# Token-tile order in the second feed-forward layer, and norm 3 of the first tile ahead of the maxima's split

## The chip, the core and the metric

The kernel runs on one core of a Trainium2 chip. The metric is the device time of one launch in microseconds (us), lower is better. Engines are named as in the profile: PE is the matrix engine (TensorE), DVE the vector engine, ACT the scalar engine, POOL GpSimd, SP the queue that issues most DMAs.

## The reference

The input has 8 batches of 256 tokens with 512 features. Four residual layers follow one another, each fed by a layer norm:

```
x = x + cross_attention(layernorm(x), ctx)        # 32 query heads, 8 key/value groups of 16
x = x + (silu(n @ w1q.T) * (n @ w3q.T)) @ w2q.T   # n = layernorm(x); ternary weights, 1365 hidden
x = x + softmax(n.T @ ctx / sqrt(512)) over rows, applied to ctx   # n = layernorm(x) ("norm 3")
x = x + top-4-of-32 experts(layernorm(x))         # 192 hidden features per expert
```

The first line's scores need the maximum of every row; the kernel calls them "maxima". The second line's last product, by `w2q`, is the second feed-forward layer, "down" below.

## The kernel before

Dense part and expert part run one after the other. The dense part (up to about 1115 us) goes in nine steps b = -1 ... 7, each a stage of a software pipeline: step b does the feed-forward, the channel attention and the routing of batch b ("back"), the attention of batch c = b + 1, and the query and key projections of batch d = b + 2. So steps 0 to 5 hold all of it, step 6 has no d, step 7 only the back part, step -1 no back part. A batch is two token tiles (tt = 0, 1) of 128 tokens.

There is no scheduler: each engine's instructions stand in the order of the source, and engines meet at counting semaphores (`s["..."]`). An instruction that waits holds back all that stands behind it on its engine.

Around the change the order in a step is:

- **PE** (`step`, L811): the first feed-forward products (L880), between them score products of batch c (`scores_a`, L773), whose row maxima DVE takes (`reduce_a`, L1063). Then down (L891 to L902): the activations stand in two halves, HI and LO (a 16-bit high part and a 16-bit rest), in `g16`; 11 hidden tiles by 2 halves by 2 token tiles are 44 matmuls (L896), with the last ten units of `scores_a` between them. Token tile tt adds into PSUM bank 4 + tt, and its last product signals `down_ready`. Each HI product waits once for ACT's `g_hi`, each LO product for POOL's `g_lo`. Then `turn_maxima` (L780), `turn_front` (L732), `keys_values` (24 + 12 products of L723), `queries` (48 of L723), which waits for `f_lo`, and `channel_scores` (L843), which waits for both tiles' `rows_hi`.
- **DVE** (`step`, L1081): the last `reduce_a`; `split_maxima` (L1074 to L1078, waits for `m_turned`); `front_low` (L1042, signals `f_lo`); then `add_and_norm` for norm 3 (LN3): for each token tile an addition out of PSUM (L1105, waits for `down_ready`), statistics (L1006, L1007), `var_eps` (L1008), and the normalisation (L1011, waits for `rstd_ready`). Then `queries_low` and `split_keys_values`.
- **POOL** (`step`, L495): computes `rstd` from `var_eps` for each token tile (`deviations`, L447). It also gets the experts' weights ready, in pieces called chunks (`split_chunk`: L468, L470, L474), eight a step, each once its DMA has landed. Ahead of norm 3's `deviations` stand `g_lo` of the last hidden pair (L508), then chunks 2 and 3 (`SPLIT_AT`, L276).
- **ACT** (`step`, L595): `front_high`, `rows_high` of tile 0 (L608), `queries_high` of (0, 1), `rows_high` of tile 1, `queries_high` of (2, 3), `exchange_chunk` of chunk 4.
- **SP** (L384): `stack_maxima` sends the split maxima to DRAM (L378) and back into `q_stack` (L381); PE's `scores_b` waits for that.

Of the kernel before, what the change touches and what calls it, by code (L numbers as in the profile page):

```python
# [26 lines left out]
TT = SEQ // P  # L27
# [33 lines left out]
HI, LO = 0, 1  # L61
# [6 lines left out]
def pair_width(hp):  # L68

    return min(2, HT - 2 * hp) * SEQ  # L70
# [57 lines left out]
def dense_layers(nc, dense, sb, sem, bank, ident, ident16, ones16, member_sum,  # L128
# [48 lines left out]
    s = {n: sem(n) for n in names}  # L177
# [86 lines left out]
    LN2, LN3, LN4 = range(3)  # L264
# [6 lines left out]
    A_IN_DOWN = ((1, 4, 7, 10), (3, 6, 9), (2, 6), (2,))  # L271
# [8 lines left out]
    def a_in_up(hp, product):  # L280

        first = sum(sum(n) for h, n in A_IN_UP.items() if h < hp) + sum(A_IN_UP[hp][:product])
        return range(first, first + A_IN_UP[hp][product])
# [34 lines left out]
    def parts(b):  # L318

        if not isinstance(b, int):  # L320
            return True, True, True, True
        return b >= 0, b + 1 < BATCH, b + 2 < BATCH, b + 3 < BATCH
# [394 lines left out]
    def _(pe):  # L717
# [47 lines left out]
        def scores_a(c, units):  # L765

            for u in units:
                g, half, qt = u // 4, u // 2 % 2, u % 2
                if u >= 2:
                    pe.wait_ge(s["a_reduced"], c * UNITS_A + u - 1)  # L770
                for r in range(2):
                    h = HPG * g + 2 * half + r
                    last = pe.matmul(bank[:, 6 + u % 2, r * SEQ:(r + 1) * SEQ],  # L773
                                     q_stack[0:ROWS_A, h, qt * P:(qt + 1) * P],
                                     k_stack[0:ROWS_A, g, :], start=True, stop=True)
                last.then_inc(s["a_ready"], 1)
# [34 lines left out]
        def step(b):  # L811
            back, c_too, d_too, e_too = parts(b)
# [54 lines left out]
            if back:  # L867
                pe.wait_ge(s["hi_ready"], b * 6 + 4)
                for hp in range(HPAIRS):
                    if hp >= 2:  # L870
                        pe.wait_ge(s["g_ready"], b * HPAIRS + hp - 1)
                    for which, (w, signal) in enumerate(((w1t, "up1_ready"), (w3t, "up3_ready"))):
                        alike = pair_width(hp) // SEQ
                        for a in range(alike):
                            h0 = (2 * hp + a) * P
                            for part in (HI, LO):
                                if hp == 0 and part == LO:
                                    pe.wait_ge(s["lo_ready"], b * 6 + 4)
                                for ft in range(FT):
                                    last = pe.matmul(bank[:, 2 * (hp % 2) + which, a * SEQ:(a + 1) * SEQ],  # L880
                                                     w[:, ft, h0:h0 + P], xT16[:, part, ft, :],
                                                     start=(ft == 0 and part == HI), stop=(ft == FT - 1 and part == LO))
                            if a == alike - 1:
                                last.then_inc(s[signal], 1)
                            if c_too:
                                scores_a(c, a_in_up(hp, which * alike + a))
                unit = A_UP
                if not (isinstance(b, int) and b == 0):

                    pe.wait_ge(s["slots_ready"], b)  # L890
                for part, ready in ((HI, "g_hi"), (LO, "g_lo")):  # L891
                    for tt in range(TT):
                        for ht in range(HT):
                            if tt == 0:
                                pe.wait_ge(s[ready], b * HPAIRS + ht // 2 + 1)
                            last = pe.matmul(bank[:, 4 + tt, :], g16[:, part, ht, tt * P:(tt + 1) * P], w2t[:, ht, :],  # L896
                                             start=(ht == 0 and part == HI), stop=(ht == HT - 1 and part == LO))
                            if part == LO and ht == HT - 1:
                                last.then_inc(s["down_ready"], 1)
                            if c_too and ht in A_IN_DOWN[TT * part + tt]:  # L900
                                scores_a(c, range(unit, unit + 1))
                                unit += 1  # L902
            else:
                scores_a(c, range(UNITS_A))
# [90 lines left out]
        turn_front(0)  # L995
        queries(0)
        all_steps(pe, step)

    @block.vector
    def _(dve):  # L1000
# [4 lines left out]
        def normalise(dst, src, tt, stats, moments, var_eps, rstd, asked, given, n, steps):  # L1005
            steps.then(dve.bn_stats(stats[:, tt], src[:, tt]), alone=True)  # L1006
            steps.then(dve.bn_aggr(moments[:, tt], stats[:, tt]))  # L1007
            dve.tensor_scalar(var_eps[:, tt:tt + 1], moments[:, tt, 1:2], EPS, None, ALU.add).then_inc(s[asked], 1)  # L1008

            dve.wait_ge(s[given], n + 1)  # L1010
            return dve.tensor_scalar(dst[:, tt], src[:, tt], moments[:, tt, 0:1], rstd[:, tt:tt + 1],  # L1011
                                     ALU.subtract, ALU.mult)
# [42 lines left out]
        def reduce_a(c, units):  # L1055
            for u in units:
                g, half, qt = u // 4, u // 2 % 2, u % 2
                h = HPG * g + 2 * half
                dve.wait_ge(s["a_ready"], c * UNITS_A + u + 1)
                dve.memset(reduce_started[:, u % 2:u % 2 + 1], 0.0)  # L1060
                for r in range(2):

                    last = dve.tensor_tensor_reduce(  # L1063
                        out=biased_scores[:, 2 * (u % 2) + r], in0=bank[:, 6 + u % 2, r * SEQ:(r + 1) * SEQ],
                        in1=mask_q[:, qt, :], scale=1.0, scalar=LEAST, op0=ALU.add, op1=ALU.max,
                        accum_out=row_max[:, qt, h + r:h + r + 1])
                last.then_inc(s["a_reduced"], 1)

        def split_maxima(c):

            steps = Chain(dve, s["m_step"], 3, c)
            dve.wait_ge(s["m_turned"], c + 1)
            turned = bank[0:TT * HEADS, 6, 0:P]
            steps.then(dve.tensor_scalar(m16[:, 0], turned, -1.0, None, ALU.mult))  # L1074
            steps.then(dve.scalar_tensor_tensor(out=m_rest[:], in0=turned, scalar=-1.0, in1=m16[:, 0],
                                                op0=ALU.mult, op1=ALU.subtract))
            steps.then(dve.tensor_copy(m16[:, 1], m_rest[:]))
            dve.tensor_tensor(m16[:, 2], m_rest[:], m16[:, 1], ALU.subtract).then_inc(s["m_split"], 1)  # L1078
            steps.end()

        def step(b):  # L1081
            back, c_too, d_too, e_too = parts(b)
            c, d, e = b + 1, b + 2, b + 3

            def add_and_norm(batch, ln, add):


                steps = Chain(dve, s["ln_step"], 3 * TT, batch * 3 + ln)
                for tt in range(TT):
                    steps.then(add(tt))  # L1090
                    normalise(xn, res, tt, stats, moments, var_eps, rstd, "stats_ready", "rstd_ready",
                              batch * 3 * TT + ln * TT + tt, steps).then_inc(s["xn_ready"], 1)
                steps.end()
# [50 lines left out]
            else:  # L1144
                reduce_a(c, range(UNITS_A))

            if c_too:
                split_maxima(c)
            if d_too:
                front_low(d)  # L1150
            if back:
                add_and_norm(b, LN3, add_ffn)
            if d_too:
                queries_low(d)
                split_keys_values(d)
            if back:
                steps = Chain(dve, s["ch_step"], 2 * FT, b)
                for first in (0, 2):
# [6 lines left out]
                    for et in (first, first + 1):  # L1165
# [3 lines left out]
                                          ALU.mult).then_inc(s["p_ready"], 1)  # L1169
                steps.end()  # L1170
                add_and_norm(b, LN4, add_channels)
                low_part(b, T_ROUTER, 4)

                steps = Chain(dve, s["route_step"], 8, b)
# [31 lines left out]
            if c_too:  # L1206
                steps = Chain(dve, s["o_step"], 4, c)
# [27 lines left out]
            if back:  # L1235
                steps = Chain(dve, s["slot_step"], 3, b)
# [25 lines left out]
        context_high(1)  # L1262
        front_norm(1)
        all_steps(dve, step)


# [633 lines left out]
```

## Time and profile before

| | us |
|---|---|
| median of 3 runs (1566.56 to 1572.15) | 1568.2 |
| the profiled execution's own time | 1573.42 |
| its span, first to last instruction | 1571.7 |

The rows below are of the profiled execution and count from its span's start. A timeline row gives the start, the duration, engine, line, operation, output and inputs, how many instructions were merged, and in brackets how long the engine had been idle and what released it.

### The profile page before, as it was taken

The page shows a single profiled execution, that of the slowest core. Times are in us where ns is not written, and L with a number is a line of the kernel's source. Part 1 is how long each engine was busy: PE and PEld are TensorE (multiplying, and loading weights), DVE is VectorE, ACT ScalarE, POOL GpSimd, SP SyncE. Part 2 cuts the span into 40 slices and gives each one's busy share as a digit, 9 for nine tenths or more (in the row PEclk, how much of TensorE's full clock was granted, in tenths as well). Part 3 has the DMA queues.
Part 4 walks back from the last instruction along what each step waited for, and adds up shares of the span by engine and source line. Part 5 has one row for each costly group of instructions (what it writes and reads, how often), then busy time and mean ns, then how long its engine had stood idle before and what let it go on. Part 6 is the DMA issues. An engine that isn't in the chain of part 4 may idle for free. (4 is left out here: it accounts for less than half of the span.)

```text
span 1571.7 us, 26680 instructions
## 1 busy us (share of the span) xinstructions
PE 1178.9 (75%) x7838; PEld 687.6 (44%) x7839; DVE 893.7 (57%) x3185; ACT 461.1 (29%) x813; POOL 761.3 (48%) x939
## 2 busy tenths in 40 slices
PE   0348799779599699689789797674098899999980
PEld 0214463453364364365365363341055455555550
DVE  8652585765675575675676574525244455545542
ACT  5004226116116115214314314312032333333330
POOL 2510275474574484575575484486323434544440
PEclk9958899889899799899889898887599999999995
DMA  8160624834844853753753852445699999877769
GB/s 320 51 127 20 164 97 135 247 121 131 222 156 133 203 174 103 185 201 107 179 195 111 203 182 84 154 156 196 234 382 353 278 301 229 151 136 128 133 106 327
DMA packets 137191, 279.64 MB, mean 178 GB/s; under 512 B 15117, under 2 KB 50645, under 8 KB 136602
## 3 DMA queue, kind: packets, MB, share of 16 engines
q1 hardware_dynamic: 73738, 120.97, 26.3%
q10 hardware_dynamic: 44304, 115.09, 22.0%
q0 software_dynamic: 19072, 42.68, 13.7%
q8 instruction: 32, 0.52, 0.1%
q14 instruction: 45, 0.37, 0.1%
HBM read 174.75 MB, written 117.32 MB: 186 GB/s over the span
## 5 line engine op out<-in xcount | busy, mean ns | idle before, releaser
L1656 PE MATMUL bank<-ring,xT 128*128 x1140 | 219.2, 329 | 17.7 <-issue 15.1
L1063 DVE CUSTOM_DVE_ANT_0 probs<-bank,mask_q 128x256 f16<-128x256 f32 x512 | 189.2, 419 | 43.6 <-issue 41.2
L474 POOL TENSOR_TENSOR w_out<-w_raw,w_out 128x512 f16<-128x512 f32 (+1 forms) x192 | 190.1, 1017 | 5.2
L1577 POOL DMA_INDIRECT acc_dram<-y,index x95 | 148.4, 1562 | 30.7 <-issue 21.8
L773 PE MATMUL bank<-k_stack,q_stack 65*128 65x256 f16 x512 | 112.5, 306 | 63.6 <-DVE row_max L1063 41.7
L1656 PEld LDWEIGHTS bank<-ring,xT 128*128 128x128 f16 x1140 | 107.7, 98 | 101.5 <-issue 59.2
L567 ACT ACTIVATE probs<-bank 128x1024 f32<-128x1024 f32 x128 | 127.8, 1024 | 74.3 <-PE bank L795 74.1
L1576 POOL TENSOR_TENSOR last_nothing<-ones 1x1 f16<-1x1 f16 x95 | 19.0, 200 | 212.7 <-ACT y L1608 114.9
L1687 PE MATMUL bank<-ring,hT 128*128 x475 | 118.4, 380 | 0.5 <-DVE hT L1820 0.5
L880 PE MATMUL bank<-xT,w1t 128*128 128x256 f16 x704 | 109.3, 309 | 10.1 <-ACT xT L603 6.2
L792 PE MATMUL bank<-mask_k,ident 128*128 128x512 f16 x256 | 101.1, 395 | 6.9 <-ACT probs L567 4.9
L880 PE MATMUL bank<-xT,w3t 128*128 128x256 f16 x704 | 105.1, 301 | 0.0
L795 PE MATMUL bank<-q_stack,k_stack 68*128 68x512 f16 x256 | 100.4, 392 | 0.0
L773 PEld LDWEIGHTS bank<-k_stack,q_stack 65*128 65x128 f16 x512 | 47.3, 105 | 112.2 <-DVE row_max L1063 73.7
L470 POOL CAST w_out<-w_raw 128x512 f16<-128x512 f32 (+1 forms) x192 | 96.2, 532 | 0.0
L1820 DVE COPY hT<-bank 128x384 f16<-128x384 f16 x95 | 34.0, 358 | 104.7 <-PE bank L1677 103.7
L447 POOL TENSOR_TENSOR rstd<-var_eps,neg_half 128x1 f32<-128x1 f32 x48 | 26.7, 556 | 134.9 <-DVE var_eps L1008 134.8
L627 ACT ACTIVATE shared<-bank,half_s 128x512 f32<-128x512 f32 (+1 forms) x48 | 31.3, 652 | 204.2 <-PE bank L880 204.2
L880 PEld LDWEIGHTS bank<-xT,w1t 128*128 128x128 f16 x704 | 75.9, 110 | 31.6 <-ACT xT L603 5.7
L896 PE MATMUL bank<-w2t,shared 128*128 128x512 f16 x352 | 89.6, 381 | 0.0
L1608 ACT ACTIVATE y<-bank,gain 128x512 f32<-128x512 f32 x95 | 65.3, 687 | 73.7 <-DMA acc_dram<-y,index 42.6
L732 PE MATMUL bank<-ident,xn 128*128 128x128 f32 x192 | 34.1, 316 | 66.2 <-DVE xn L1011 47.1
(239 smaller groups left out, 2243.6 us busy)
## 6 DMA issues: line engine op xcount, KB each, us to landing
w_dram<-w_out ACTq DMA_DIRECT2D x66, 640.0 KB
ring<-w_dram SPq DMA_DIRECT2D x32, 1280.0 KB, 10.9
x_rows<-xs_dram ACTq DMA_DIRECT2D x95, 264.0 KB, 4.5
w_raw<-gu ACTq DMA_DIRECT2D x64, 384.0 KB, 5.2
xs_dram<-zeros_dram SPq DMA_DIRECT2D x8, 1056.0 KB, 15.0
q_stack<-q_dram SPq DMA_DIRECT2D x32, 256.0 KB, 8.3
w_raw<-da ACTq DMA_DIRECT2D x32, 256.0 KB, 6.0
w_raw<-db ACTq DMA_DIRECT2D x64, 128.0 KB
```

The costliest lines, as they stand in the source:

```text
L470: ins = pool.tensor_copy(dst, src)
L474: ins = pool.tensor_tensor(dst, src, high, ALU.subtract)
L567: act.activation(probs[:, u % PROBS], bank[:, 2 * (u % 2):2 * (u % 2) + 2, :].rearrange("p a n -> p (a n)"), ACT.Exp, scale=1.0 / 4.0).the ...
L773: last = pe.matmul(bank[:, 6 + u % 2, r * SEQ:(r + 1) * SEQ], q_stack[0:ROWS_A, h, qt * P:(qt + 1) * P], k_stack[0:ROWS_A, g, :], start=Tr ...
L792: pe.matmul(out.rearrange("p (a n) -> p a n", a=2), ident16[:], mask_k[:, kt, :].unsqueeze(1).to_broadcast([P, 2, SEQ]), start=True, stop= ...
L795: last = pe.matmul(out, k_stack[0:ROWS_B, g, kt * P:(kt + 1) * P], q_stack[0:ROWS_B, h:h + 2, :].rearrange("k h q -> k (h q)"), start=Fals ...
L880: last = pe.matmul(bank[:, 2 * (hp % 2) + which, a * SEQ:(a + 1) * SEQ], w[:, ft, h0:h0 + P], xT16[:, part, ft, :], start=(ft == 0 and par ...
L896: last = pe.matmul(bank[:, 4 + tt, :], g16[:, part, ht, tt * P:(tt + 1) * P], w2t[:, ht, :], start=(ht == 0 and part == HI), stop=(ht == H ...
L1063: last = dve.tensor_tensor_reduce(out=biased_scores[:, 2 * (u % 2) + r], in0=bank[:, 6 + u % 2, r * SEQ:(r + 1) * SEQ], in1=mask_q[:, qt, ...
L1577: pool.indirect_dma_start(out=acc_dram[u % 2], out_offset=bass.IndirectOffsetOnAxis(ap=index[:, u], axis=0), in_=y32[:, u % XBUFS, :], in_ ...
L1656: last = pe.matmul(bank[:, 2 + u % 2, 0:GU], xT[:, u % XBUFS, lp, ft, :], columns(slot, ft // 2, rp, ft % 2 * GU, GU), start=(ft == 0 and ...
L1687: last = pe.matmul(bank[:, 6 + u % 2, :], hT[:, u % 2, left_, :], columns(slot, half, part, 2 * GU, DM), start=(j == 0), stop=(j == len(pr ...
```

## The change

In down, the loop over token tiles goes outside the loop over the halves: tile 0 gets HI and LO, then tile 1. In the DVE's order, norm 3 of tile 0 goes ahead of `split_maxima` and `front_low`, and that of tile 1 stays where both were. No instruction is added or taken away. `Chain` objects, which count the semaphore `ln_step`, are now made per token tile, with the same values as before.

```diff
@@ PE, step
-                for part, ready in ((HI, "g_hi"), (LO, "g_lo")):
-                    for tt in range(TT):
+                for tt in range(TT):
+                    for part, ready in ((HI, "g_hi"), (LO, "g_lo")):
                         for ht in range(HT):
                             if tt == 0:
                                 pe.wait_ge(s[ready], b * HPAIRS + ht // 2 + 1)
...
-                            if c_too and ht in A_IN_DOWN[TT * part + tt]:
+                            if c_too and ht in A_IN_DOWN[TT * tt + part]:
@@ DVE, step
-            def add_and_norm(batch, ln, add):
+            def add_and_norm(batch, ln, add, part=0):
...
-                steps = Chain(dve, s["ln_step"], 3 * TT, batch * 3 + ln)
-                for tt in range(TT):
+                steps = Chain(dve, s["ln_step"], 3, (batch * 3 + ln) * TT + (part == 2))
+                for tt in range(TT) if part == 0 else (part - 1,):
+                    if steps.n == 3:
+                        steps.end()
+                        steps = Chain(dve, s["ln_step"], 3, (batch * 3 + ln) * TT + tt)
...
+            if back:
+                add_and_norm(b, LN3, add_ffn, 1)
             if c_too:
                 split_maxima(c)
             if d_too:
                 front_low(d)
             if back:
-                add_and_norm(b, LN3, add_ffn)
+                add_and_norm(b, LN3, add_ffn, 2)
```

DVE in step 0, from behind the last `reduce_a`: before,

```order
L1074 TENSOR_SCALAR m<-bank 64x128 [waits m_turned]
L1075 SCALAR_TENSOR_TENSOR m_rest<-bank,m 64x128 [waits m_step]
L1077 CAST m<-m_rest 64x128 [waits m_step]
L1078 TENSOR_TENSOR m<-m_rest,m 64x128 [waits m_step]
L1042 TENSOR_TENSOR xTf<-bank,xTf 128x512 [waits f_hi] x2
L1105 SCALAR_TENSOR_TENSOR res<-bank,ffn_scale,res 128x512 [waits down_ready]
L1006 BN_STATS stats<-res 128x6 [waits ln_step]
L305 MEMSET nothing 1x1 [waits ln_step]
L1007 BN_AGGR moments<-stats 128x2
L1008 TENSOR_SCALAR var_eps<-moments 128x1 [waits ln_step]
L1011 TENSOR_SCALAR xn<-res,moments,rstd 128x512 [waits rstd_ready]
```

The same place of DVE's order in the changed kernel, where L1109 is the addition that was L1105:

```order
L1109 SCALAR_TENSOR_TENSOR res<-bank,ffn_scale,res 128x512 [waits down_ready]
L1006 BN_STATS stats<-res 128x6 [waits ln_step]
L305 MEMSET nothing 1x1 [waits ln_step]
L1007 BN_AGGR moments<-stats 128x2
L1008 TENSOR_SCALAR var_eps<-moments 128x1 [waits ln_step]
L1011 TENSOR_SCALAR xn<-res,moments,rstd 128x512 [waits rstd_ready]
L1074 TENSOR_SCALAR m<-bank 64x128 [waits m_turned]
L1075 SCALAR_TENSOR_TENSOR m_rest<-bank,m 64x128 [waits m_step]
L1077 CAST m<-m_rest 64x128 [waits m_step]
L1078 TENSOR_TENSOR m<-m_rest,m 64x128 [waits m_step]
L1042 TENSOR_TENSOR xTf<-bank,xTf 128x512 [waits f_hi] x2
```

The wait for `rstd_ready`, which POOL signals, now stands ahead of the maxima's split and of `front_low`.

PE in step 7, where no scores stand in down (in steps 0 to 6 the score products of L773 stand at the same places of the sequence before and after): before,

```order
L896 MATMUL bank<-w2t,shared 128x512 [waits g_hi,slots_ready]
L896 MATMUL bank<-w2t,shared 128x512 [waits g_hi] x10
L896 MATMUL bank<-w2t,shared 128x512 x11
L896 MATMUL bank<-w2t,shared 128x512 [waits g_lo] x11
L896 MATMUL bank<-w2t,shared 128x512 x11
L843 MATMUL bank<-xs_row,ctx 128x512 [waits rows_hi,ctx_lo,g_ready]
```

The same place of PE's order in the changed kernel:

```order
L896 MATMUL bank<-w2t,shared 128x512 [waits g_hi,slots_ready]
L896 MATMUL bank<-w2t,shared 128x512 [waits g_hi] x10
L896 MATMUL bank<-w2t,shared 128x512 [waits g_lo] x11
L896 MATMUL bank<-w2t,shared 128x512 x22
L843 MATMUL bank<-xs_row,ctx 128x512 [waits rows_hi,ctx_lo,g_ready]
```

The waits for POOL's `g_lo` moved 11 matmuls forward, and tile 0 is complete after 22 matmuls instead of 33.

## Rows read from the trace of the kernel before

**Rows 1.** The page's busy times: busy us, share of the span, instructions.
```profile
PE 1178.9 (75%) x7838; PEld 687.6 (44%) x7839; DVE 893.7 (57%) x3185; ACT 461.1 (29%) x813; POOL 761.3 (48%) x939
```
**Rows 2.** PE's waits, 200 to 1060 us: us in total, times, longest.
```profile
PE bank L843 <- ACT xs_row L608: 22.7, 7, 10.0
...
PE bank L723 <- DVE xTf L1042: 2.1, 4, 1.3
```
**Rows 3.** Timeline of DVE in step 0, and in step 7.
```profile
222.03 0.42 DVE L1063 CUSTOM_DVE_ANT_0 probs<-bank,mask_q 128x256 f16<-128x256 f32 x1
...
223.52 0.28 DVE L1074 TENSOR_SCALAR m<-bank 64x128 f16<-64x128 f32 x1 [1.06 <-PE bank L780]
...
224.16 1.13 DVE L1077 CAST m<-m_rest 64x128 f16<-64x128 f32 x1
...
225.91 1.27 DVE L1042 TENSOR_TENSOR xTf<-bank,xTf 128x512 f16<-128x512 f32 x2
227.11 0.73 DVE L1105 SCALAR_TENSOR_TENSOR res<-bank,ffn_scale,res 128x512 f32<-128x512 f32 x1
...
230.10 0.75 DVE L1105 SCALAR_TENSOR_TENSOR res<-bank,ffn_scale,res 128x512 f32<-128x512 f32 x1
...
1059.69 0.55 DVE L1011 TENSOR_SCALAR xn<-res,moments,rstd 128x512 f32<-128x512 f32 x1 [6.52 <-POOL rstd L447]
```
**Rows 4.** Timeline of POOL in step 0.
```profile
216.26 0.67 POOL L508 TENSOR_TENSOR shared<-shared 128x256 f16<-128x256 f32 x1
...
222.34 0.19 POOL L468 TENSOR_TENSOR pool_nothing<-ones 1x1 f16<-1x1 f16 x1 [0.84 <-DMA w_raw<-db]
...
224.05 2.95 POOL L474 TENSOR_TENSOR w_out<-w_raw,w_out 128x512 f16<-128x512 f32 x3
229.05 0.55 POOL L447 TENSOR_TENSOR rstd<-var_eps,neg_half 128x1 f32<-128x1 f32 x1 [2.05 <-DVE var_eps L1008]
```
**Rows 5.** Timeline of PE in step -1 (first row) and in step 0.
```profile
135.49 0.38 PE L792 MATMUL bank<-mask_k,ident 128*128 128x512 f16 x1 [1.93 <-DVE q L1050]
...
217.58 1.03 PE L896 MATMUL bank<-w2t,shared 128*128 128x512 f16 x4
...
225.50 1.50 PE L723 MATMUL bank<-wv,ctxT 128*128 128x128 f16 x24
227.24 5.41 PE L723 MATMUL bank<-xTf,wq 128*128 128x256 f16 x48 [0.23 <-DVE xTf L1042]
234.81 2.63 PE L843 MATMUL bank<-xs_row,ctx 128*128 128x512 f16 x8 [2.16 <-ACT xs_row L608]
```
**Rows 6.** Timeline of DVE in step -1: first and last instruction of the maxima's split.
```profile
122.99 0.28 DVE L1074 TENSOR_SCALAR m<-bank 64x128 f16<-64x128 f32 x1 [0.57 <-PE bank L780]
...
123.87 0.28 DVE L1078 TENSOR_TENSOR m<-m_rest,m 64x128 f16<-64x128 f32 x1
```
**Rows 7.** Timeline rows of POOL and PE in step 1 and in step 6.
```profile
347.33 2.95 POOL L474 TENSOR_TENSOR w_out<-w_raw,w_out 128x512 f16<-128x512 f32 x3
...
357.40 2.37 PE L843 MATMUL bank<-xs_row,ctx 128*128 128x512 f16 x8 [2.09 <-ACT xs_row L608]
...
944.59 2.94 POOL L474 TENSOR_TENSOR w_out<-w_raw,w_out 128x512 f16<-128x512 f32 x3
...
954.16 3.57 PE L843 MATMUL bank<-xs_row,ctx 128*128 128x512 f16 x8 [10.05 <-ACT xs_row L608]
```
**Rows 8.** PE timeline row, and windows with busy us per engine, granted clock, DMA.
```profile
538.33 1.11 PE L732 MATMUL bank<-ident,xn 128*128 128x128 f32 x4 [3.60 <-DVE xn L1011]
...
234.81:238.81 4.00, 4.00 (x12) 1.54 (x13) 2.08 (x5) 0.60 (x2) 1.09 (x1) 0.63 0.98 331
538.33:542.33 4.00, 3.26 (x15) 2.09 (x16) 2.56 (x9) 1.07 (x2) 2.70 (x3) 0.50 0.63 190
841.39:845.39 4.00, 4.00 (x19) 1.84 (x20) 2.08 (x5) 1.80 (x4) 1.09 (x1) 1.00 0.97 336
```
**Rows 9.** SP's queue in step 0: the maxima on their way back.
```profile
228.22 0.65 SPq L381 DMA_DIRECT2D q_stack<-m_dram  x2
```

## Prediction, made before the changed kernel ran

> **What bounds the kernel now.** I read the page's busy times first: PE is the busiest engine with 75% of the span, POOL has 48% [rows 1]. Since nothing is added or removed, the question is only where PE waits around the moved work. The list of PE's waits shows two that this change touches: PE waits 22.7 us in seven steps for ACT's high part of norm 3's rows (L608), and 2.1 us for DVE's `front_low` (L1042) [rows 2]. The first is some 2.1 us in each of steps 0 to 5 and 10.0 us in step 6. So norm 3 of both tiles does end PE's wait, and starting it earlier looks right. `front_low` is only just in time: in step 0 PE waits 0.23 us for it [rows 5].
>
> Then I laid step 0's timelines beside each other. DVE ends its last maximum at about 222.46, stands idle 1.06 us until PE has turned the maxima (223.52), splits them up to 225.91, does `front_low` up to 227.18, and norms tile 0 from 227.11 to 230.10 and tile 1 from 230.10 [rows 3]. POOL, which must give `rstd`, ends chunk 3 at 224.05 + 2.95 = 227.00 and then stands idle for 2.05 us until DVE asks (229.05) [rows 4]. Today DVE asks late enough to find POOL free. That is what the change undoes.
>
> **The change, part by part.**
>
> *PE's order in down.* Tile 0 is complete 11 matmuls earlier, but DVE gets to its addition only behind the last `reduce_a`, whose score product stands in the last quarter in both kernels, so the signal has no taker. Against that, the low half of the last hidden tile is wanted earlier: at the matmul that now starts at 217.58, while POOL's `g_lo` for it is there at 216.26 + 0.67 = 216.93 [rows 4, 5], 0.65 us before. In the other steps the same difference is 0.2 to 0.65 us. I cost this part at nothing; the cover is POOL's lead of 0.2 us at the least, and if it is gone PE waits for a few tenths a step.
>
> *Tile 0's norm ahead of the split.* DVE could begin at 222.46 instead of idling; it asks for `rstd` 1.94 us after the addition's start (229.05 less 227.11 [rows 3, 4]), at 224.40. But on POOL chunk 3 stands ahead and ends at E = 227.00 in step 0. DVE's wait for `rstd` then holds back `split_maxima`, `front_low` and all behind them. The last step of this very trace shows such a wait: with no split ahead of the norm, DVE sat 6.52 us for POOL [rows 3]. Chunk 3's time hangs on its DMA and on POOL's own queue, neither of which the change moves. E lies 7.8 us ahead of the old start of `channel_scores` in step 0 (234.81) and 7.1 us in step 1 (347.33 + 2.95 = 350.28 against 357.40) [rows 5, 7]; that distance decides.
>
> From E on, in step 0's durations: power, normalisation and hand-over take 230.10 less 229.05 = 1.05 us; then the split. Beside POOL's chunk it takes 2.39 us (223.52 to 225.91, with a cast of 1.13 us); in step -1, with POOL idle, 123.87 + 0.28 less 122.99 = 1.16 us [rows 3, 6]. After the change POOL is idle then, waiting for tile 1, so I take 1.16; with 2.39 as the other end every step would lose 1.23 us more. `front_low` and the hand-over to PE take 227.24 less 225.91 = 1.33. So `queries` starts at E + 3.54, its 48 matmuls take 5.41 and the next can follow about 0.16 before their end: `channel_scores` at E + 8.79. The other path to it, tile 1's norm, takes 234.81 less 230.10 = 4.71 us from its addition's start, at E + 3.41, hence E + 8.12, which is earlier. So the old end of this stage, tile 1's rows, gives way to a new one, `queries` behind `front_low`.
>
> Trainium skill, "SBUF — State Buffer", section "SBUF: two separate sides": VectorE in a two-port mode and GpSimd exclude each other for a whole instruction. By that rule the split is short once POOL idles, as taken here; without it the sum would be some 8.6 us larger (7 steps of 1.23).
>
> *Sum at an unchanged clock.* Step 0: 227.00 + 8.79 = 235.79 against 234.81 [rows 5], +1.0. Step 1: 350.28 + 8.79 = 359.07 against 357.40 [rows 7], +1.7. Steps 2 to 5 have the same pattern, 1.6 to 1.7 each. Step 6 has no `front_low`: tile 1's addition follows at E + 2.21, PE at E + 6.92; with E = 944.59 + 2.94 = 947.53 that is 954.45 against 954.16 [rows 7], +0.3. Step 7: DVE waits for POOL before and after, 0. Together +9.6 us. To that comes `queries_low`, which DVE can do only behind the later `queries`. In step -1, where `scores_b` follows `queries` directly, PE waited 1.93 us for it [rows 5]; `channel_scores` now covers 8 matmuls of 0.22 us of that, and 0.2 us in six steps are left, +1.
>
> *The split's other takers.* SP's `stack_maxima` hangs on it. The split ends at E + 2.2 = 229.2 instead of 225.9; the DMA back into `q_stack` is issued 3.3 us later too (228.22 today [rows 9]), at 231.5, and PE needs it near 237.5: hidden by `queries`. SP's later DMAs wait for `queries` results anyway. ACT's `exchange_chunk` 4 comes behind the later `queries`; POOL's low parts then lie closer to PE's demand, which I cost at nothing.
>
> *The clock.* PE today idles 0.23 us ahead of `queries` and 2.16 ahead of `channel_scores`. After the change nearly all of the idle time lies ahead of `queries`: from 227.00 [rows 5] to E + 3.54 = 230.54 it is 3.5 us in step 0, the shortest of the six. Behind its idle times of about 2.1 us, 4 of the 6 steps show a lower granted clock (0.63 over 4 us in step 0) and 2 do not (1.00 in step 5) [rows 8]. Behind idle times of 3.5 us or more it was 0.50 to 0.57 over 4 us, 1.2 GHz or nearly, in all 15 cases of the trace; one stands in the rows, 3.60 us idle and then 0.50 [rows 8]. So I expect `queries` at the lower level in all six. Four us at 0.63 lose 4 times 0.37, 1.5 us of work, today in four steps; four us at 0.50 lose 2.0, after the change in six. 12 less 6 is +6.
>
> Sum: 9.6 + 1 + 6 = +17 us (16.6). The profiled execution would go from 1573.4 to 1590. It lies 5 us above the median; on the median, 1568.2, the forecast is **1585 us**, 1.1% slower.
>
> **Rivals.** A measurement of this kernel can tell some 0.3% (4.7 us) from no change.
>
> *The clock holds.* If PE's idle time ahead of `queries` costs no clock, and the lower clock of four steps at `channel_scores` goes with its wait: 9.6 + 1 less 6 = +5 (4.6), 1573. For it: two of six idle times of 2 us cost nothing. Against it: 15 of 15 at 3.5 us and more.
>
> *The delay is swallowed.* Each step's start has PE waits for DVE behind POOL's chunk 0 and its scatter. If those were set by DMAs that the stage does not move, the later stage would cost nothing: 1568 to 1572. Against it: chunk 0 is exchanged by ACT at the end of the step, behind the same PE work, so it moves too.
>
> *Faster, by an early chunk.* If POOL were through with chunk 3 before DVE asks, tile 0's norm would fill DVE's idle 1.06 us and the split would move by less: tile 0's norm takes 2.99 us (227.11 to 230.10), the split starts 1.9 us later than now, takes 1.2 to 2.4, and PE's `queries` starts about 0.8 later, `channel_scores` about 1.6 us earlier: 6 steps, -10 us, 1558. It decides at E = old `channel_scores` start less 8.79, in step 0 at 226.0, 1 us before the 227.00 of the trace; in step 1 1.7 us before. The chunk would have to come that much earlier in every step, and nothing here moves it.
>
> *Heavier.* Later `queries` also delay chunk 4's exchange, by what they end later and by the 2.0 us of clock, about 3 us in step 0, while PE's demand further on moves by 1.0 + 2.0 less 1.5 = 1.5 us. POOL splits chunk 4 and does the low parts of the channel attention behind it, so its lead before PE shrinks by 1.5 us a step. Should that lead be less, or the split stay near its slow end, some 1 us a step comes on top: +23, 1591.
>
> **How the numbers follow.** The forecast gets 0.62, heavier 0.15, the clock holds 0.12, swallowed 0.06, faster 0.05. The range 1572 to 1592 takes in the first three. Slower by over 0.3% are the forecast, heavier, and a part of the clock's case, whose 1573 lies on the bound: 0.82; within 0.3%: 0.13; faster 0.05.
>
> **What would show it.** DVE's L1011 of tile 0 should wait 2.6 us and more for POOL in steps 0 to 6, where POOL answers at once today (229.05, 0.55 us [rows 4]). PE's wait ahead of `queries` should be 3.5 us and more, with a granted clock near 0.5 behind it, and its wait ahead of `channel_scores` should be gone in steps 0 to 5. The cast of the maxima should take about 0.22 us. The prediction is wrong if DVE's wait is under 1 us, if PE still waits at `channel_scores`, or if `queries` runs at full clock.

## The result, and the profile after

| | before | changed |
|---|---|---|
| median of 4 runs, us | 1569.83 (1566.56 to 1572.15) | 1591.87 (1581.57 to 1592.70) |
| ratio, 95% interval | | 1.0127 (1.0080 to 1.0173) |
| profiled execution, us | 1573.42 | 1592.70 |
| its span, us | 1571.7 | 1591.0 |
| PE's first matmul of the expert part, us from the span's start | 1123.04 | 1140.43 |

The median of the kernel before has one run more than the 1568.2 that the prediction started from. The ratios are given as they were recorded; a ratio worked out from two medians differs from them by up to 0.0015.

The kernel became 1.3% slower, where 1.1% was forecast. The median of 1591.87 lies 6.9 us above the 1585 of the forecast and 0.1 us below the upper end of its range, 1592. The profiled execution went to 1592.7, where 1590 was forecast. Of the 19.3 us between the two spans, 17.4 (1140.43 less 1123.04) arise in the dense part. The other 1.9 us lie in the expert part, which is the same program in both kernels. Over the ten traces of this document that part took 447.3 to 450.5 us, so 1.9 us are within its own scatter.

The page's busy times of the changed kernel; what answers to [rows 1]:

```profile
PE 1182.4 (74%) x7838; PEld 692.3 (44%) x7839; DVE 894.1 (56%) x3185; ACT 461.8 (29%) x813; POOL 761.8 (48%) x939
```

DVE and POOL do the same work in the same time. PE is busy 3.5 us longer with the same 7838 instructions, a first sign that some ran at another clock. This is a difference of two larger changes: the matmuls of `queries` take 12.7 us longer in the whole trace (11.2 of them in steps 0 to 5), those of `channel_scores` (L843) 3.5 and those of `scores_b` (L792, L795) 6.9 us less.

PE's waits in the changed kernel, 200 to 1080 us (us in total, times, longest); what answers to [rows 2]:

```profile
PE bank L723 <- DVE xTf L1042: 23.5, 6, 5.6
...
PE bank L843 <- ACT xs_row L608: 10.6, 1, 10.6
...
PE bank L792 <- DVE q L1050: 0.4, 2, 0.2
```

The wait ahead of `channel_scores` (L843) fell from 22.7 us in seven steps to 10.6 us in one. That is the gain which the change reaches. The wait for `front_low` (L1042) rose from 2.1 to 23.5 us. PE lost more at the one place than it won at the other. (The wait of step 7 ahead of `channel_scores`, 11.24 us before and 10.43 after, lies behind both windows.)

Timeline of DVE in step 0 of the changed kernel, from behind the last maximum; what answers to [rows 3]:

```profile
221.84 0.75 DVE L1109 SCALAR_TENSOR_TENSOR res<-bank,ffn_scale,res 128x512 f32<-128x512 f32 x1
...
223.57 0.15 DVE L1008 TENSOR_SCALAR var_eps<-moments 128x1 f32<-128x1 f32 x1
226.76 0.55 DVE L1011 TENSOR_SCALAR xn<-res,moments,rstd 128x512 f32<-128x512 f32 x1 [3.04 <-POOL rstd L447]
227.22 0.28 DVE L1074 TENSOR_SCALAR m<-bank 64x128 f16<-64x128 f32 x1
...
227.85 0.22 DVE L1077 CAST m<-m_rest 64x128 f16<-64x128 f32 x1
228.10 0.28 DVE L1078 TENSOR_TENSOR m<-m_rest,m 64x128 f16<-64x128 f32 x1
228.31 1.27 DVE L1042 TENSOR_TENSOR xTf<-bank,xTf 128x512 f16<-128x512 f32 x2
229.51 0.73 DVE L1109 SCALAR_TENSOR_TENSOR res<-bank,ffn_scale,res 128x512 f32<-128x512 f32 x1
```

Timeline of POOL at the same place; what answers to [rows 4]:

```profile
221.60 0.19 POOL L468 TENSOR_TENSOR pool_nothing<-ones 1x1 f16<-1x1 f16 x1 [0.64 <-DMA w_raw<-db]
221.73 1.50 POOL L470 CAST w_out<-w_raw 128x512 f16<-128x512 f32 x3
223.32 2.90 POOL L474 TENSOR_TENSOR w_out<-w_raw,w_out 128x512 f16<-128x512 f32 x3
226.18 0.55 POOL L447 TENSOR_TENSOR rstd<-var_eps,neg_half 128x1 f32<-128x1 f32 x1
```

DVE now uses the stretch in which it was idle before, and asks for `rstd` at 223.57. POOL is inside chunk 3 then, until 223.32 + 2.90 = 226.22, and its own row shows no idle time ahead of `rstd`: the request lay in the queue. The chunk itself stands where it stood, as the prediction took it: it ends 3.55 to 5.92 us behind `turn_maxima` in steps 0 to 6 (3.68 to 5.45 before), 4.2 us on average (4.3 before). DVE waits 3.04 us with the split and `front_low` behind it. Once it gets there the split is short: 228.10 + 0.28 less 227.22 is 1.16 us, where it was 2.46 (2.39 up to the start of the instruction behind it, as [rows 3] were read), and its cast takes 0.22 us, where it was 1.13.

Timeline of PE in the changed kernel, step 0 and, below, `queries` of step 2 and `channel_scores` of step 7; what answers to [rows 5]:

```profile
222.67 0.27 PE L780 MATMUL bank<-ident,row_max 128*128 128x128 f32 x1
...
224.96 1.50 PE L723 MATMUL bank<-wv,ctxT 128*128 128x128 f16 x24
229.64 8.27 PE L723 MATMUL bank<-xTf,wq 128*128 128x256 f16 x48 [3.17 <-DVE xTf L1042]
237.75 1.89 PE L843 MATMUL bank<-xs_row,ctx 128*128 128x512 f16 x8
239.84 0.38 PE L792 MATMUL bank<-mask_k,ident 128*128 128x512 f16 x1 [0.21 <-DVE q L1050]
...
483.08 5.41 PE L723 MATMUL bank<-xTf,wq 128*128 128x256 f16 x48 [3.67 <-DVE xTf L1042]
...
1080.58 5.14 PE L843 MATMUL bank<-xs_row,ctx 128*128 128x512 f16 x12 [10.43 <-ACT xs_row L608]
```

The same 48 matmuls of `queries`, 5.41 us before, take 8.27 us in step 0, behind an idle time of 3.17 us. In step 2, behind 3.67 us, they take 5.41. Windows of PE over the first 4 us of both (busy us and instructions of PE, PEld, DVE, ACT, POOL, then granted clock, DMA share, GB/s); what answers to [rows 8]:

```profile
229.60:233.60 4.00, 3.96 (x19) 2.86 (x20) 3.03 (x6) 0.00 (x0) 1.68 (x2) 0.50 0.13 25
...
483.10:487.10 4.00, 4.00 (x37) 3.58 (x38) 3.22 (x7) 1.05 (x3) 1.68 (x2) 1.00 0.13 25
```

At 0.50, which is 1.2 GHz, PE gets 19 matmuls done in 4 us, at 1.00, 2.4 GHz, 37.

All steps of the profiled executions, times in us. "Later" is the start of `channel_scores`, counted from PE's `turn_maxima` of the same step, changed less before:

| step | 0 | 1 | 2 | 3 | 4 | 5 | 6 |
|---|---|---|---|---|---|---|---|
| DVE waits for `rstd` of tile 0, before | 0.67 | 0.68 | 0.68 | 0.68 | 0.68 | 0.68 | 0.68 |
| the same, changed | 3.04 | 5.43 | 3.53 | 3.44 | 3.31 | 3.93 | 3.55 |
| split of the maxima, before | 2.46 | 3.50 | 2.64 | 2.01 | 2.02 | 2.47 | 2.37 |
| `queries`, changed (before 5.41) | 8.27 | 7.55 | 5.41 | 7.08 | 7.08 | 8.27 | none |
| `channel_scores` later | 3.48 | 4.17 | 1.00 | 3.21 | 3.08 | 4.34 | 0.54 |

The last row's sum is 19.8 us. The excess of `queries` over 5.41 is 2.86 + 2.14 + 0 + 1.67 + 1.67 + 2.86 = 11.2 of it, and 8.6 are left for the order alone. At the start of `scores_b`, the next unit of PE, the steps together are 17.9 us later, so 1.9 of the 19.8 are given back on the way. Two things are added up in this: in step 0 the 8 matmuls of `channel_scores` that took 2.63 us in [rows 5] take 1.89, and `scores_b` now comes later behind them, as it waits for `queries_low`.

### The profile page after: what moved, and what is told of

Same layout as the page of the kernel before. It is cut to its first block and busy times, and to the rows that moved or that the text cites. A ratio compares the mean times of both kernels' runs of the same rounds, so it can differ in the third digit from the quotient of the medians.

```text
span 1591.0 us, 26680 instructions
## 1 busy us (share of the span) xinstructions
PE 1182.4 (74%) x7838; PEld 692.3 (44%) x7839; DVE 894.1 (56%) x3185; ACT 461.8 (29%) x813; POOL 761.8 (48%) x939
## 5 line engine op out<-in xcount | busy, mean ns | idle before, releaser
L773 PE MATMUL bank<-k_stack,q_stack 65*128 65x256 f16 x512 | 112.2, 306 | 67.5 <-DVE row_max L1063 46.0
L792 PE MATMUL bank<-mask_k,ident 128*128 128x512 f16 x256 | 97.5, 381 | 8.2 <-ACT probs L567 5.4
L773 PEld LDWEIGHTS bank<-k_stack,q_stack 65*128 65x128 f16 x512 | 47.1, 104 | 116.0 <-DVE row_max L1063 77.9
L795 PE MATMUL bank<-q_stack,k_stack 68*128 68x512 f16 x256 | 97.2, 380 | 0.0
L1815 DVE TENSOR_TENSOR h<-silu,bank 128x192 f32<-128x192 f32 x95 | 33.6, 354 | 93.5 <-ACT silu L1604 93.5
## 6 DMA issues: line engine op xcount, KB each, us to landing
ring<-w_dram SPq DMA_DIRECT2D x32, 1280.0 KB, 11.2
```

The lines of the kernel that those rows point to most:

```text
L792: pe.matmul(out.rearrange("p (a n) -> p a n", a=2), ident16[:], mask_k[:, kt, :].unsqueeze(1).to_broadcast([P, 2, SEQ]), start=True, stop= ...
L795: last = pe.matmul(out, k_stack[0:ROWS_B, g, kt * P:(kt + 1) * P], q_stack[0:ROWS_B, h:h + 2, :].rearrange("k h q -> k (h q)"), start=Fals ...
```

## The experiments

The explanation to be tested has three parts: DVE's order alone makes the loss; it does so because POOL's chunk 3 stands ahead of `rstd`; and about half of the loss is PE's clock behind the longer idle time. Against it stand PE's order in down as a cause, the new order of DVE as a loss in itself, and a clock that would have fallen anyway. Four kernels ran on one chip with 13 runs of the kernel before (median 1567.49), and four on another with 15 (1566.32). Line numbers shift by a few where a kernel has more lines.

### Each half of the change alone

PE's loops as changed, DVE as before:

```diff
-                for part, ready in ((HI, "g_hi"), (LO, "g_lo")):
-                    for tt in range(TT):
+                for tt in range(TT):
+                    for part, ready in ((HI, "g_hi"), (LO, "g_lo")):
...
-                            if c_too and ht in A_IN_DOWN[TT * part + tt]:
+                            if c_too and ht in A_IN_DOWN[TT * tt + part]:
```

> Only the matrix engine's half of the change: token tile 0 gets both halves, then tile 1; the vector engine's order is the old one. Theory (the loss is the vector engine's wait for POOL's rstd behind chunk 3): no change, ratio 1.000 within 0.3%, about 1570 us, since nobody takes the earlier down_ready and POOL's g_lo stays 0.2 to 0.65 us ahead. Rival (the low products, wanted 11 matmuls earlier, wait for g_lo and shift the score products): 0.3 to 0.6 us a step, up to 1574, with idle time of PE ahead of L896 in steps 0 to 6.

Measured: 1567.33 us (10 runs, 1559.89 to 1571.03), ratio 0.9997 (0.9975 to 1.0018). The PE half does nothing to the time. Timeline of POOL and PE in this kernel's step 0, the last `g_lo` and the matmuls that want it:

```profile
214.34 0.67 POOL L508 TENSOR_TENSOR shared<-shared 128x256 f16<-128x256 f32 x1
...
215.66 1.03 PE L896 MATMUL bank<-w2t,shared 128*128 128x512 f16 x4
```

POOL is through at 215.01, 0.65 us before PE wants it, the lead on which the prediction's zero rested. In step 1 of this kernel the old order of DVE met POOL's chunk too: its timeline row

```profile
349.30 0.55 DVE L1011 TENSOR_SCALAR xn<-res,moments,rstd 128x512 f32<-128x512 f32 x1 [2.17 <-POOL rstd L447]
```

has 2.17 us of wait for POOL, 1.5 more than the 0.67 of steps 0 and 2 to 6. The old order's distance from the chunk was short already. In the same step POOL had not begun the chunk when the split ran, and the split took 1.17 us. PE waited for `g_lo` in step 7 alone, once for 0.83 us.

DVE's order as changed, PE's loops as before:

```diff
+            if back:
+                add_and_norm(b, LN3, add_ffn, 1)
             if c_too:
                 split_maxima(c)
             if d_too:
                 front_low(d)
             if back:
-                add_and_norm(b, LN3, add_ffn)
+                add_and_norm(b, LN3, add_ffn, 2)
```

> Only the vector engine's half: norm 3 of tile 0 ahead of the split of the maxima, with the old order of the second feed-forward layer. Theory: the whole loss of the changed kernel, ratio about 1.012, 1588 to 1592 us; in steps 0 to 6 the first L1011 waits 3.0 to 5.5 us for POOL, and PE idles 3 to 5.6 us ahead of queries. Rival (the matrix engine's half carries a part): less than that by more than 4 us.

Measured: 1583.05 us (4 runs, 1577.51 to 1583.76), ratio 1.0114 (1.0081 to 1.0147). This half has the wait: timeline rows of DVE and of PE in its step 0.

```profile
223.81 0.55 DVE L1011 TENSOR_SCALAR xn<-res,moments,rstd 128x512 f32<-128x512 f32 x1 [3.31 <-POOL rstd L447]
...
226.69 5.41 PE L723 MATMUL bank<-xTf,wq 128*128 128x256 f16 x48 [3.45 <-DVE xTf L1042]
```

So DVE's half carries the loss, all of it within the intervals (1.0114 against 1.0127 and, on the other chip, 1.0147). The expected ratio of about 1.012 came, but the 1588 to 1592 us did not: 1583.05 is 5 us below them, far enough for the sign that had been set for a part of PE's half. Some 2 us of this are the kernel before, which has 1567.49 here and 1569.83 above: 1.012 times 1567.49 is 1586. As to the rest, PE's half alone, at 0.9997 and 1.0018 at most, leaves it a part of 3 us at most, which these runs cannot tell from nothing. Step 0 of this trace also shows `queries` at full clock (5.41) behind 3.45 us of idle time, and its step 4 does so too; it is the fastest of the four runs, 1577.51 us.

### Chunk 3 behind norm 3, in both orders of DVE

POOL splits chunk 3 after the low parts of norm 3's rows, with nothing else altered:

```diff
-    SPLIT_AT = {4: (1,), 5: (2, 3)}
+    SPLIT_AT = {4: (1,), 5: (2,)}
...
                 rows_low(b, LN3)
+                split_chunk(b, 3)
                 split_chunk(b, 4)
```

On the changed kernel:

> The changed kernel, with POOL's chunk 3 behind norm 3's two rstd and the low part of its rows, so that POOL is free when the vector engine asks. Theory: the wait for rstd is 0.7 us, queries starts some 4.6 us behind turn_maxima instead of 7 to 9.4, at full clock; the loss turns into a gain: channel_scores 1.6 us earlier than before the change in steps 0 to 5 (-10 us), 2 us in step 6, and step 7 does not wait for POOL either (-6 us): 1548 to 1556 us, ratio 0.986 to 0.991. Rival (the order itself costs, the split and front_low stand 3 us later whatever POOL does): 1570 us or more. Second rival (chunk 3 then delays the low parts of the channel attention): PE waits at L860, up to 2 us a step of the gain is lost.

Measured: 1548.71 us (4 runs, 1547.94 to 1549.72), ratio 0.9894 (0.9861 to 0.9926) to the kernel before. Two rows of POOL, one of DVE and two of PE in its timeline of step 0:

```profile
224.30 0.55 POOL L447 TENSOR_TENSOR rstd<-var_eps,neg_half 128x1 f32<-128x1 f32 x1 [2.82 <-DVE var_eps L1009]
...
233.53 1.50 POOL L470 CAST w_out<-w_raw 128x512 f16<-128x512 f32 x3
...
224.89 0.55 DVE L1012 TENSOR_SCALAR xn<-res,moments,rstd 128x512 f32<-128x512 f32 x1 [0.67 <-POOL rstd L447]
...
227.77 5.41 PE L724 MATMUL bank<-xTf,wq 128*128 128x256 f16 x48 [0.81 <-DVE xTf L1043]
233.02 1.89 PE L844 MATMUL bank<-xs_row,ctx 128*128 128x512 f16 x8
```

POOL now waits for DVE and not the other way round. DVE's wait is the 0.67 us of the exchange itself, PE waits 0.81 us, `queries` runs at full clock in all six steps, and `channel_scores` follows without a wait. With the chunk out of the way the changed order is 1% faster than the kernel before, so nothing is left of the changed kernel's loss. How much of this gain belongs to the order, and how much to the chunk's new place, takes the next run to tell. The second rival, that PE would then wait for POOL's low parts of the channel attention, did not come true: there is one such wait, of 0.41 us, in step 7 (0.27 before).

On the kernel before:

> The kernel before, with the same move of POOL's chunk 3. Its norm did not wait for POOL in steps 0 to 6, so by the waits alone only step 7 gains, 6 us, 1564 us. If the exclusion of POOL and the vector engine is what makes the split of the maxima 2.0 to 3.5 us long, it shrinks to 1.16 in all seven steps, another 9 us: 1554 to 1557, ratio about 0.991. Either way this tells what the change is worth once POOL is out of the way: with the theory, e3_chunk3_later is 0 to 5 us faster than this one.

Measured: 1552.28 us (4 runs, 1549.38 to 1553.15), ratio 0.9910 (0.9876 to 0.9944). DVE's split and PE in its timeline of step 0:

```profile
224.71 0.28 DVE L1075 TENSOR_SCALAR m<-bank 64x128 f16<-64x128 f32 x1 [1.06 <-PE bank L781]
...
225.34 0.22 DVE L1078 CAST m<-m_rest 64x128 f16<-64x128 f32 x1
225.59 0.28 DVE L1079 TENSOR_TENSOR m<-m_rest,m 64x128 f16<-64x128 f32 x1
...
228.03 5.40 PE L724 MATMUL bank<-xTf,wq 128*128 128x256 f16 x48
234.90 1.89 PE L844 MATMUL bank<-xs_row,ctx 128*128 128x512 f16 x8 [1.47 <-ACT xs_row L609]
```

This is 1.7 us below the 1554 to 1557 that were expected, with the ratio as expected. Moving the chunk alone is worth 15.2 us here, and the pair tells why. In the old order DVE waited for POOL in steps 0 to 6 only the 0.67 us of the exchange itself, so what went is something else: the split takes 1.16 us in this kernel (225.59 + 0.28 less 224.71), at the same place of the same order where it took 2.01 to 3.50 beside POOL's chunk. How the two meet is seen in step 1 of the kernel before, in a POOL instruction of the chunk and the last one of the split:

```profile
347.33 1.16 POOL L474 TENSOR_TENSOR w_out<-w_raw,w_out 128x512 f16<-128x512 f32 x1
...
347.37 1.27 DVE L1078 TENSOR_TENSOR m<-m_rest,m 64x128 f16<-64x128 f32 x1
```

POOL's instruction ends at 348.49, and DVE's, which takes 0.28 us alone, at 348.64. In each of steps 0 to 6 of that trace the split's last instruction ends 0.14 or 0.15 us behind the POOL instruction in which it began. By this it waits for the whole of that instruction, and does not just run slower beside it.

Besides, the clock at `channel_scores` is another: PE idles 1.4 to 1.5 us ahead of it instead of 2.1, and the granted clock behind is 1.00 in all of steps 0 to 5, where it was lower in four. At the start of `channel_scores` the seven steps are 8.1 us earlier than before, at that of `scores_b` 11.6; the 3.5 us between them are this clock. In addition step 7 no longer waits for the chunk: DVE's wait for `rstd` is 0.70 us where it was 6.52 [rows 3], and PE's before `channel_scores` 5.43, where it was 11.24. Between the two kernels with the chunk moved, the changed order is 3.6 us faster (1552.28 less 1548.71; the two ranges, of four runs each, overlap by 0.3 us). `channel_scores` starts 0.56 to 0.67 us earlier in it in steps 0 to 5 and 1.15 us in step 6. That is all that this new order is worth, once nothing is in its way.

### PE kept busy while it waits

In the changed kernel, 14 matmuls into a bank that `queries` then overwrites stand between `keys_values` and `queries`. They add work and change no input of anything:

```diff
                 keys_values(d)
+                if back:
+                    for i in range(BUSY):        # BUSY = 14
+                        pe.matmul(bank[:, 3, :], wq16[:, HI, i % FT, 0:P], wq16[:, HI, i % FT, :],
+                                  start=True, stop=True)
                 queries(d)
```

> The changed kernel with 14 extra matmuls of 512 columns (wq16 by wq16 into PSUM bank 3, whose values nobody reads and which queries overwrites) between keys_values and queries, so that PE works through most of its wait for front_low: 3.0 us of work in a wait of 3.2 to 5.6 us. Theory (the clock is a term of its own: queries took 7.1 to 8.3 us in five of six steps instead of 5.4): queries runs at 1.00 in most steps and the time falls by some 8 to 11 us against the changed kernel, to 1578 to 1584. Rival (queries' length hangs on something else, such as what else reads SBUF then): no gain, 1589 to 1593.

The changed kernel itself, on the same chip:

> The changed kernel once more, on the chip of the last three, to compare them with. 1581 to 1593 us, ratio 1.008 to 1.017, as measured.

Measured: 1579.0 us with the added matmuls (6 runs, 1572.84 to 1582.41; ratio 1.0076, 1.0045 to 1.0108), 1589.44 without (4 runs, 1584.29 to 1594.53; 1.0147, 1.0105 to 1.0189). Rows of PE's timeline in step 0 with them, and in step 1:

```profile
224.74 3.19 PE L917 MATMUL bank<-wq 128*128 128x512 f16 x14
228.26 5.42 PE L724 MATMUL bank<-xTf,wq 128*128 128x256 f16 x48 [0.33 <-DVE xTf L1047]
...
346.13 3.19 PE L917 MATMUL bank<-wq 128*128 128x512 f16 x14
351.77 7.08 PE L724 MATMUL bank<-xTf,wq 128*128 128x256 f16 x48 [2.46 <-DVE xTf L1047]
```

Without them, PE in step 0:

```profile
228.84 8.14 PE L723 MATMUL bank<-xTf,wq 128*128 128x256 f16 x48 [3.34 <-DVE xTf L1042]
```

More work makes the kernel 10.4 us faster. DVE's waits are the same (3.22 to 5.34 us against 3.20 to 5.36 in steps 0 to 5), and `queries` runs at full clock in five steps of six. It stays at the lower clock in step 1, where the matmuls cover only the first part of the wait and 2.46 us of it are left. The excess over 5.41 in `queries` is 1.7 us in all with the matmuls and 13.9 without, 12.2 us less. So the clock's part of the loss is shown by doing: 10.4 us, about half of it. The two sets of runs do not overlap, but each spreads over 10 us, so that the 10.4 are known to some 7 us only. The changed kernel's own runs point the same way: of its eight, on both chips, the five with a mean granted clock of 0.880 to 0.886 took 1591.64 to 1594.53 us, the three with 0.890 to 0.892 took 1581.57 to 1586.24. With the clock held, 12.7 us of loss stay (1579.0 less 1566.32, 7 to 17 by the interval), which is the order alone and what is left of the clock in step 1.

### Something to do in the wait

Here tile 0's statistics and its request for `rstd` go first, then the split and `front_low`, and only then the wait for `rstd` with the normalisation:

```diff
-        def normalise(..., n, steps):
+        def normalise(..., n, steps, between=None):
...
             dve.tensor_scalar(var_eps[:, tt:tt + 1], ...).then_inc(s[asked], 1)
+            if between:
+                between()
             dve.wait_ge(s[given], n + 1)
...
+            def others():
+                if c_too:
+                    split_maxima(c)
+                if d_too:
+                    front_low(d)
             if back:
-                add_and_norm(b, LN3, add_ffn, 1)
-            if c_too:
-                split_maxima(c)
-            if d_too:
-                front_low(d)
+                add_and_norm(b, LN3, add_ffn, 1, others)
+            else:
+                others()
```

> The changed kernel, but the split of the maxima and front_low stand in DVE's order between tile 0's var_eps and its normalisation, so the wait for rstd holds back neither. POOL is untouched. Theory (the loss is what stands behind DVE's wait): the wait gets filled, front_low ends some 4.5 us behind turn_maxima, channel_scores starts 9.7 to 11: 1.5 us a step earlier than before the change instead of 3 to 4 later, and PE idles little ahead of queries: 1555 to 1562 us, ratio 0.990 to 0.995. Rival (POOL being busy is itself the cost, whatever stands behind the wait): 1570 us or more.

Measured: 1558.02 us (10 runs, 1552.95 to 1560.26), ratio 0.9952 (0.9936 to 0.9968). Timeline of DVE and PE in step 0:

```profile
223.06 0.15 DVE L1008 TENSOR_SCALAR var_eps<-moments 128x1 f32<-128x1 f32 x1
223.13 0.27 DVE L1076 TENSOR_SCALAR m<-bank 64x128 f16<-64x128 f32 x1
...
223.75 0.53 DVE L1079 CAST m<-m_rest 64x128 f16<-64x128 f32 x1
...
224.91 1.27 DVE L1044 TENSOR_TENSOR xTf<-bank,xTf 128x512 f16<-128x512 f32 x2
226.54 0.55 DVE L1013 TENSOR_SCALAR xn<-res,moments,rstd 128x512 f32<-128x512 f32 x1 [0.37 <-POOL rstd L447]
...
226.24 5.41 PE L723 MATMUL bank<-xTf,wq 128*128 128x256 f16 x48 [0.28 <-DVE xTf L1044]
231.72 1.89 PE L843 MATMUL bank<-xs_row,ctx 128*128 128x512 f16 x8
```

With POOL's order untouched, 3 us of waiting shrink to 0.37, since 3 us of DVE's other work (223.13 to 226.18) lie in it; it is 1.01 us in step 1 and 1.58 in step 6. The earlier norm that cost 23.1 us (1589.44 less 1566.32) gains 8.3 when its wait stands behind that work. The split overlaps the chunk again, and takes 1.74 to 2.44 us.

Both together, the last edit and chunk 3 behind norm 3:

> Both: split and front_low inside tile 0's norm, and POOL's chunk 3 behind norm 3. Theory: the split takes 1.16 us, front_low is there when PE asks for it, queries starts 3.7 us behind turn_maxima, channel_scores near 9.0 instead of 9.7: 0.5 to 0.9 us a step better than chunk 3 later alone, 1543 to 1547. Rival (from here on another engine sets the pace): no difference from chunk 3 later alone, 1549.

Measured: 1543.53 us (4 runs, 1543.34 to 1544.69), ratio 0.9867 (0.9834 to 0.9900). Timeline of DVE and PE in step 0:

```profile
223.35 0.27 DVE L1077 TENSOR_SCALAR m<-bank 64x128 f16<-64x128 f32 x1
...
224.44 1.27 DVE L1045 TENSOR_TENSOR xTf<-bank,xTf 128x512 f16<-128x512 f32 x2
225.64 0.53 DVE L1014 TENSOR_SCALAR xn<-res,moments,rstd 128x512 f32<-128x512 f32 x1
...
226.02 5.40 PE L724 MATMUL bank<-xTf,wq 128*128 128x256 f16 x48
231.26 1.89 PE L844 MATMUL bank<-xs_row,ctx 128*128 128x512 f16 x8
```

DVE does not wait for tile 0's `rstd` at all, PE waits neither ahead of `queries` nor of `channel_scores` in steps 0 to 5, and the latter starts 8.87 us behind `turn_maxima` there, where it was 11.1 to 12.6 before the change. This version beats both kernels, by 22.8 us the one before and by 45.9 us the changed one.

## Why the prediction was right, and where not

The direction, the place and the mechanism came as the prediction put them: 1.3% and, on a second chip, 1.5% (1.0147) against 1.1%. The median lies in the range by 0.1 us only. The clock's term was mis-sized and the rule under it did not hold, the term for `queries_low` was too small, and both errors were partly covered by others of the opposite sign.

- **PE's order in down, nothing.** Held: ratio 0.9997, with the 0.65 us of lead in step 0.
- **Tile 0's norm behind chunk 3.** Held. "2.6 us and more in steps 0 to 6" was 3.04 to 5.43. In step 0, E was 226.22, and `queries` began 3.42 behind it (3.54 forecast). Without the clock's 2.86, `channel_scores` began at E + 8.67 (8.79).
- **The split at 1.16 us.** Held in all seven steps. The page of the Trainium skill that the prediction named, "SBUF — State Buffer", section "SBUF: two separate sides", says that a VectorE instruction in a two-port mode and one of GpSimd exclude each other for a whole instruction. It says the same of a VectorE instruction with two inputs in SBUF, as the split's last one has, beside one of GpSimd that reads SBUF. The traces agree: the unchanged old order lost its slow split as soon as the chunk was elsewhere, and beside the chunk the split's last instruction ends 0.14 or 0.15 us behind POOL's.
- **Sum at an unchanged clock, +9.6.** It was 8.6. Step 7 was unchanged in kind (PE waited 10.43 us against 11.24).
- **`queries_low`, +1: too small.** It cost 1.8 us. Without a wait, `scores_b` starts 1.73 us behind `channel_scores` at full clock (steps 2 and 5 before). In the changed kernel it is 2.01 us in steps 1 to 4 and 2.10 in steps 0 and 5, each time 0.05 to 0.15 us behind the end of `queries_low`. The prediction counted the idle time, 0.2 us a step (0.12 to 0.21 measured), and left out the 0.16 us by which an unhindered matmul starts before the end of the one ahead of it, which it had counted for `queries`.
- **The clock, +6: mis-sized.** The text went from "15 of 15" idle times of 3.5 us or more to "`queries` at the lower level in all six". (The 15 are those of the dense part; two more, in the expert part, were followed by 0.50 too. The clock's record begins at 68.6 us, behind four others.) It was five of six. Step 2 kept the full clock behind 3.67 us of idle time, one of the things that the prediction had named as signs of its being wrong. Over this kernel and its two relatives (18 idle times of 3.2 to 5.6 us ahead of `queries` in steps 0 to 5) 15 were followed by the lower clock and 3 were not. The second part of the term was the price of one fall, 2.0 us, read over a window of 4 us. In `queries` the excess was up to 2.86, as the lower clock lasted longer than the 4 us that I had read. The five cost 11.2 us where six were to cost 12, so these two errors met. The third part, 6 us saved at `channel_scores`, missed most: the 19.8 us at its start were 17.9 at that of `scores_b`, with 1.8 us of `queries_low` added between them, so 3.7 us were given back and not 6. What the lower clock lasts beyond that start falls on `scores_b` (6.9 us less matmul time in the changed trace); no gain from it shows in the dense part. Net the clock cost 7.5 and not 6; the busy PE took 10.4 away, give or take 7.
- **The sum.** 8.6 + 1.8 + 11.2 less 3.7 is 17.9. Step 0's `turn_maxima` stood 0.5 us earlier than before (222.67 against 223.21), which makes the 17.4 of the dense part. The rest of each step is not the same in both traces either: from one `turn_maxima` to the next, the change is -0.7 us in step 2 (1.3 in the stretch up to `scores_b`) and 5.5 in step 5 (4.7). These differences cancel over the dense part, and no run tells their cause. Forecast were 16.6. The terms were off in both directions, so that the sum stands better than its parts.

Of the rivals, *the clock holds* is contradicted by the trace, where `queries` ran at the lower clock in five of six steps, and by its own test: where PE was kept busy, the time was 12.7 us (7 to 17) above the kernel before, not 5. *Swallowed* falls with the 17.4 us by which the dense part ended later. *Faster, by an early chunk* did not happen of itself. Its condition was right, though: once chunk 3 was out of the way by design, the kernel gained 18.8 us, more than the 10 forecast for that case. The 10 were right for what they covered: `channel_scores` starts 1.2 to 2.7 us earlier in steps 0 to 5 than before the change, 10.5 us together. Left out were the 2.3 us of step 6 and the 6.1 us that PE waits less in step 7 (5.12 against 11.24). *Heavier* set a further 1 us a step on the chunks' lead before PE; no such wait for POOL appeared in steps 0 to 6.

What stays open: why the lower clock followed most idle times of about 3.5 us and not others, and what makes the rest of single steps longer or shorter.

## What to carry to other kernels

An early start for work that asks another engine for something is worth only as much as that engine's queue allows: read where the answering engine stands when the question would come, and if it is inside a long piece, put the question early but the wait late. A wait placed in front of work that others need turns one engine's queue into everybody's delay, and on PE it can cost as much again in clock. When an experiment moves the obstacle, run it on the old order too: here most of the gain, 15.2 of 18.8 us, had nothing to do with the order that was being studied.

## What the runs showed of the hardware

- A chain of four small DVE instructions (the split, 64 partitions by 128 elements) takes 1.16 us with POOL idle and 2.01 to 3.50 us beside POOL's float32 pieces of 128x512; the cast among them goes from 0.22 to 1.13 us in step 0. The last of the four ends 0.14 or 0.15 us behind the POOL instruction in which it began, in all seven steps. POOL's own pieces show no such spread (three of them take 2.89 or 2.90 us alone and 2.94 to 3.01 beside the split).
- Behind PE idle times that differ by tenths of a microsecond, the clock may fall or not: 3.17 us idle and then 0.50 in step 0, 3.67 us and then 1.00 in step 2 of the same execution.
- 3.19 us of matmuls whose results nobody reads made the kernel 10.4 us faster (known to some 7 us); the 48 matmuls behind them ran at 2.4 GHz in five of six steps, where they had in one and, in the second trace of the same kernel, in none.
